# A mixture-of-experts router whose first seven steps are interleaved with the last seven steps of the attention before it

### What is the reference?

```python
h = layer_norm_g(patches @ W_mlp + b_mlp)          # 64 images x 36 tokens, width 256
h = layernorm(h + attention(h) @ w_o)              # 16 heads of 16; softmax(q k^T / 4 + decay + causal) v per image
# mixture of experts on T = 2304 tokens, 64 experts in 8 groups, 6 chosen per token
shared = silu(x @ sg_w.T) * (x @ su_w.T) @ sd_w.T
scores = sigmoid(x @ gate_w.T) + gate_bias         # best 4 groups, then top 6
routed = sum over the chosen experts of w * (silu(x @ eg) * (x @ eu)) @ ed
out = layernorm(h + shared + routed)
```

### What does the change do?

On ACT, DVE, PE and POOL the attention walk stops after step 31 (`hold=True`), and the attention functions of steps 32 to 38 are put ahead of, or between, the router's functions of its steps 0 to 6. On SP the walk stops too; the first two router tiles are loaded right after it, and in router step t the store of attended pair 25 + t is followed by the load of tile t + 1. Because both stages now use the same PSUM banks in the same steps, PE gets waits that order the two uses. A scratch buffer and one expanded-key buffer change places, so that the router may write `acc`.

```diff
--- before.py
+++ after.py
@@ -42,6 +42,8 @@
 TRI = 3
 GROUPS = -(-HEADS // TRI)
 SETUP = PAIRS
+LAST = IMAGES // 2
+OPEN = 2 * PAIRS
 VW = DH + 1
 ROWS_AT_ONCE = 2
 PACK = HALF // ROWS_AT_ONCE
@@ -244,12 +246,11 @@
         vs, _n = carve(_n, [A_SLOTS, D], "u n")
         hTs, _n = carve(_n, [A_SLOTS, DC, P], "u c n")
         assert _n <= SHARED_W
-        kexp0, _n = carve(2 * PACK * CT, [2, PACK, CT], "a h t")
+        kexp1, _n = carve(0, [2, PACK, CT], "a h t")
+        kexp0, _n = carve(_n, [2, PACK, CT], "a h t")
         vrep, _n = carve(_n, [PAIRS, 2, D], "r i d")
         vbd, _n = carve(_n, [PAIRS, 2, HEADS, VW], "r i h w")
         assert _n <= SHARED_W
-        tmp, _n = carve(0, [4, CT], "n t")
-        assert _n <= 2 * PACK * CT
         sc = sb("sc", [P, 2, HEADS, SEQ])
         mx = sb("mx", [P, 2, HEADS])
         pr = sb("pr", [P, 4, GROUPS * TRI * SEQ])
@@ -279,7 +280,8 @@
         desti = sb("desti", [P, 2, TOPK], U32)
         ids = sb("ids", [P, TILES, TOPK], U32)
         acc = sb("acc", [P, TILES, D])
-        kexp = [kexp0, acc[:, :, :].rearrange("p t d -> p (t d)")[:, 0:2 * PACK * CT].rearrange("p (a h t) -> p a h t", a=2, h=PACK)]
+        kexp = [kexp0, kexp1]
+        tmp = acc[:, :, :].rearrange("p t d -> p (t d)")[:, 0:4 * CT].rearrange("p (n t) -> p n t", n=4)
 
         tb = sb("tb", [P, 6, EXPERTS])
         tb2 = sb("tb2", [P, 6, 2, EXPERTS])
@@ -324,10 +326,18 @@
 
             return (TILES - u + E_SLOTS - 1) // E_SLOTS
 
+        def last_pair(step, behind):
+
+            def late(t, n, u):
+                k = t + behind if isinstance(t, int) else IMAGES
+                if k < IMAGES // 2:
+                    step(k, k // (2 * PAIRS), k % (2 * PAIRS))
+            return late
+
         def walk_pairs(eng, steps, before=()):
 
 
-            walk(eng, IMAGES // 2, steps, 2 * PAIRS, before=before)
+            walk(eng, IMAGES // 2, steps, 2 * PAIRS, before=before, hold=True)
 
         def table_rows(s):
             return table[0:1, s * 2 * T_COLS:(s + 1) * 2 * T_COLS] if isinstance(s, int) else table[0:1, bass.ds(s * 2 * T_COLS, 2 * T_COLS)]
@@ -387,8 +397,8 @@
 
 
             def load_c(t, n, u):
-                if isinstance(t, int) and t < 2:
-                    pairs = -(-(t + 1) * P // (2 * SEQ))
+                if isinstance(t, int) and t <= OPEN:
+                    pairs = -(-(t + 1) * P // (2 * SEQ)) if t < OPEN else LAST
                     for k in range(min(4, pairs)):
                         sp.wait_ge(a_stored[k], 32 * -(-(pairs - k) // 4))
                 wait(sp, S["a_turned"], t - 1)
@@ -396,22 +406,16 @@
                 wait(sp, S["r_sum"], t - 1)
                 sp.dma_start(hi[:, u, :], rows_of(h_dram, t)).then_inc(h_in[u], 16)
 
-            def store_last(t, n, u):
-                if isinstance(t, int) and t == IMAGES // 2 - 1:
-                    load_c(0, 0, 0)
-                    load_c(1, 0, 1)
-                store_a(t, n, u)
-
-            walk_pairs(sp, [(load_v, 0), (store_last, SETUP + 3), (set_pads, 0)])
+            walk_pairs(sp, [(load_v, 0), (store_a, SETUP + 3), (set_pads, 0)])
             sp.dma_start(sent[SPARE:SPARE + P, :], xe[:, 0, 0, :]).then_inc(S["pads_out"], 16)
-            for u in range(4):
-                sp.wait_ge(a_stored[u], 16 * 2 * CHUNKS * PAIRS // 4)
-
-            def load_rest(t, n, u):
-                if not isinstance(t, int) or t >= 2:
-                    load_c(t, n, u)
-
-            walk(sp, TILES, [(load_rest, 0)])
+            load_c(0, 0, 0)
+            load_c(1, 0, 1)
+
+            def load_next(t, n, u):
+                if not isinstance(t, int) or 1 <= t < TILES - 1:
+                    load_c(t + 1, n + u, 1 - u)
+
+            walk(sp, TILES - 1, [(last_pair(store_a, LAST - SETUP - 3), 0), (load_next, 0)], peel=OPEN)
 
 
             sp.wait_ge(S["slots_set"], 1)
@@ -529,7 +533,7 @@
                     pool.indirect_dma_start(sent, bass.IndirectOffsetOnAxis(ap=desti[:, u, j:j + 1], axis=0),
                                             dsp[:, u, j, :], None).then_inc(rows_sent[u], 16)
 
-            walk(pool, TILES, [(power("r_var", "r_rstd", ve, rs), 1), (send, 5)])
+            walk(pool, TILES, [(last_pair(shift, LAST - SETUP), 0), (last_pair(mask_v, LAST - SETUP), 0), (power("r_var", "r_rstd", ve, rs), 1), (send, 5)], peel=OPEN)
 
 
             def send_y(s, v, u):
@@ -650,7 +654,8 @@
                 row = acc[:, bass.ds(t, 1), :] if not isinstance(t, int) else acc[:, t:t + 1, :]
                 act.activation(dsp[:, u, :, 0:D], row.to_broadcast([P, TOPK, D]), ACT.Copy).then_inc(S["h2_copied"], 1)
 
-            walk(act, TILES, [(h2T_out, 2), (aT_out, 0), (keep_h2, 2), (gate_out, 2), (shared_silu, 3), (copy_h2, 4)])
+            walk(act, TILES, [(last_pair(pT_out, LAST - SETUP - 2), 0), (h2T_out, 2), (aT_out, 0), (keep_h2, 2), (gate_out, 2), (last_pair(exps, LAST - SETUP), 0),
+                              (shared_silu, 3), (copy_h2, 4)], peel=OPEN)
 
 
 
@@ -783,8 +788,6 @@
                     return
                 mul, done, out = (("k_mul", "k_rot", krot[:, :]), ("q_mul", "q_rot", qT[:, u // PAIRS, 0, :]))[r - 1]
                 part = tmp[:, 2 * (r - 1):2 * r, :]
-                if isinstance(t, int) and c == 0:
-                    dve.wait_ge(S["x_stats"], 2 * TILES)
                 wait(dve, S[done], c)
                 for k, table in enumerate(("cos", "sin")):
                     dve.tensor_tensor(images(part[:, k, :]), images(banks[k][:, 0:CT]), per_image(const[table]), ALU.mult).then_inc(S[mul], 1)
@@ -1032,7 +1035,7 @@
 
             dve.wait_ge(S["counts_start"], 1)
             dve.wait_ge(S["ids_made"], 1)
-            walk(dve, TILES, [(r_sum, 1), (add_bias, 3), (r_start, 1), (group_max, 3), (r_aggr, 1), (group_top, 3), (r_eps, 1),
+            walk(dve, TILES, [(last_pair(soft, LAST - SETUP), 0), (last_pair(divide, LAST - SETUP - 3), 0), (r_sum, 1), (add_bias, 3), (r_start, 1), (group_max, 3), (r_aggr, 1), (group_top, 3), (r_eps, 1),
                               (count, 4), (group_index, 3), (shared_add, 6), (table_rows_out, 5), (group_equal, 3), (place_all, 4), (group_mask, 3),
                               (r_norm, 1), (mask_scores, 3), (place_chosen, 4), (top, 3), (shared_multiply, 4), (top_index, 3),
                               (place_sum, 4), (top_sum, 3), (top_equal, 3), (top_eps, 3), (table_tiles, 4), (finish_rows, 4), (table_columns, 4), (choose, 3), (top_inverse, 3)])
@@ -1167,6 +1170,9 @@
             def turn(t, n, u):
                 pe.wait_ge(S["exped"], t + 1)
                 wait(pe, S["pT_out"], t)
+                if isinstance(t, int) and t > LAST - 4:
+                    pe.wait_ge(S["h2T_out"], t - LAST + 4)
+                    pe.wait_ge(S["gate_sig"], t - LAST + 4)
                 for g in range(GROUPS):
                     w = TRI * SEQ
                     b, k = (2, g) if g < 4 else (3, g - 4)
@@ -1177,6 +1183,8 @@
                 pe.wait_ge(S["pT_out"], t + 1)
                 pe.wait_ge(S["v_masked"], t + 1)
                 wait(pe, S["attended"], t - 1)
+                if isinstance(t, int) and t > LAST - 3:
+                    pe.wait_ge(S["counted"], t - LAST + 3)
                 for g in range(GROUPS):
                     heads = min(TRI, HEADS - TRI * g)
                     k = heads * SEQ
@@ -1192,8 +1200,7 @@
 
 
             pe.wait_ge(S["late_in"], 16 * 4)
-            pe.wait_ge(S["attended"], CHUNKS * PAIRS)
-            pe.wait_ge(S["biased"], CHUNKS * PAIRS)
+            pe.wait_ge(S["q_mul"], 2 * CHUNKS)
 
             def turn_a(t, n, u):
                 pe.wait_ge(a_in[u], 16 * (n + 1))
@@ -1212,6 +1219,8 @@
             def turn_h2(t, n, u):
                 pe.wait_ge(S["h2_ready"], t + 1)
                 wait(pe, S["h2T_out"], t)
+                if isinstance(t, int) and t < 4:
+                    pe.wait_ge(S["pT_out"], LAST - 3 + t)
                 for c in range(DC):
                     last = pe.transpose(banks[2][:, c * P:(c + 1) * P], h2[:, u, c * P:(c + 1) * P], ident)
                 last.then_inc(S["h2_turned"], 1)
@@ -1227,6 +1236,8 @@
 
                 pe.wait_ge(S["chosen"], t + 1)
                 wait(pe, S["counted"], t - 1)
+                if isinstance(t, int) and t < 4:
+                    pe.wait_ge(S["attended"], LAST - 3 + t)
                 pe.matmul(banks[4 + u][:, 0:EXPERTS], const["before"], chosen[:, u, :], start=True, stop=True)
                 pe.matmul(banks[4 + u][:, EXPERTS:2 * EXPERTS], const["ones"], chosen[:, u, :], start=True, stop=True).then_inc(S["ranked"], 1)
 
@@ -1234,6 +1245,8 @@
             def shared_up(t, n, u):
                 pe.wait_ge(S["h2T_out"], t + 1)
                 wait(pe, S["sh_act"], t)
+                if isinstance(t, int) and t == 0:
+                    pe.wait_ge(S["biased"], LAST)
                 for part in range(2 * SHARED // P):
                     for c in range(DC):
```

(2 more changed lines are left out.)

### Where does the old version spend its time?

The page is one execution under the profiler, slowest core; times in us unless marked ns, Lnnn a source line. Parts: engine busy times, 40 slices in busy tenths (PEclk is TensorE's granted clock), DMA queues, the critical chain, the costliest instruction groups (busy, mean ns, idle before and its releaser), DMA issues.

```text
span 742.0 us, 18079 instructions
## 1 busy us (share of the span) xinstructions
PE 631.5 (85%) x4372; PEld 524.6 (71%) x4373; DVE 447.1 (60%) x1611; ACT 302.4 (41%) x634; POOL 421.6 (57%) x495
## 2 busy tenths in 40 slices
PE   6999899999878677777339989899999999995685
PEld 5788667877757565556228878788888888884453
DVE  3966378888749688778724445444545454453474
ACT  0122455655537666665203333334334343331022
POOL 2766366676713777777732555555555465556222
PEclk9999999999969899998769999999999999998799
DMA  7997267555542433432335686766776655552894
GB/s 269 355 307 222 72 178 183 147 142 147 145 116 78 127 123 122 134 114 94 107 117 138 184 288 183 220 205 186 242 219 189 201 163 159 167 160 97 302 399 190
DMA packets 85817, 133.36 MB, mean 180 GB/s; under 512 B 13584, under 2 KB 65040, under 8 KB 85776
## 3 DMA queue, kind: packets, MB, share of 16 engines
q1 hardware_dynamic: 64560, 88.96, 41.0%
q0 software_dynamic: 13440, 36.83, 13.4%
q10 hardware_dynamic: 7776, 7.08, 2.8%
HBM read 134.21 MB, written 54.83 MB: 255 GB/s over the span
## 4 chain that ended last, share of the span: by engine, by line
PE 40%; SPq 20%; issue 19%; POOL 6%; DVE 6%; ACT 4%; DMA 3%; ACTq 1%; DVEq 0%; POOLq 0%
PE bank L1298 8%; SPq L433 6%; SPq L425 6%; PE bank L1143 5%; PE bank L1100 5%; SPq L104 5%; PE bank L1239 4%; PE bank L1314 4%; POOL dispatched_rows L529 3%; POOL rs L480 2%; PE bank L1185 2%; PE bank L1276 2%; ACT dsp L651 2%; PE bank L1118 2%; PE bank L1162 2%
## 5 line engine op out<-in xcount | busy, mean ns | idle before, releaser
L539 POOL DMA_INDIRECT expert_rows<-shared,ids x172 | 164.9, 959 | 139.6 <-DVE shared L1059 108.7
L1298 PE MATMUL bank<-shared,pr 128*128 x688 | 164.0, 382 | 0.0
L1298 PEld LDWEIGHTS bank<-shared,pr 128*128 128x128 f32 x688 | 125.0, 192 | 13.7
L1049 DVE TENSOR_SCALAR kept_ids<-xe,lowest,cst 128x1 uint32<-128x1 uint32 x172 | 39.1, 269 | 157.2 <-ACT pr L666 149.6
L529 POOL DMA_INDIRECT dispatched_rows<-dsp,desti x108 | 106.1, 983 | 32.8 <-issue 32.8
L480 POOL TENSOR_TENSOR rs<-ve,minus_half 128x1 f32<-128x1 f32 x72 | 44.7, 623 | 95.5 <-DVE ve L732 94.1
L660 ACT ACTIVATE pr<-bank 128x512 f32<-128x512 f32 x86 | 51.4, 597 | 99.8 <-PE bank L1276 98.9
L1314 PE MATMUL bank<-shared,pr 128*128 x344 | 88.4, 380 | 0.0
L666 ACT ACTIVATE pr<-bank 128x256 f32<-128x256 f32 x86 | 33.0, 383 | 99.6 <-PE bank L1298 99.6
L1276 PE MATMUL bank<-cst,xe 128*128 128x128 f32 x344 | 53.3, 278 | 16.7 <-DMA xe<-dispatched_rows 16.6
L1276 PEld LDWEIGHTS bank<-cst,xe 128*128 128x128 f32 x344 | 42.1, 143 | 29.6 <-issue 13.6
(11 more groups left out here) (168 smaller groups left out, 1164.6 us busy)
## 6 DMA issues: line engine op xcount, KB each, us to landing
shared<-w_moe SPq DMA_DIRECT2D x172, 384.0 KB
xe<-dispatched_rows SPq DMA_DIRECT2D x172, 129.0 KB
shared<-expert_rows SPq DMA_DIRECT2D x18, 768.0 KB, 6.2
dispatched_rows<-xe SPq DMA_DIRECT2D x65, 129.0 KB, 2.9
shared<-patches_t SPq DMA_DIRECT2D x18, 384.0 KB, 5.0
shared<-patches SPq DMA_DIRECT2D x18, 384.0 KB, 5.5
shared<-v_rows SPq DMA_DIRECT2D x96, 72.0 KB
expert_rows<-shared,ids POOLq DMA_INDIRECT x172
```

What stands on the lines that cost most here:

```text
L539: pool.indirect_dma_start(ys, bass.IndirectOffsetOnAxis(ap=ids2[:, u, i:i + 1], axis=0), ye[:, u, i, :], None).then_inc(y_sent[u], 16)
L1298: last = pe.matmul(banks[2 + u % 2][:, i * 2 * INTER:(i + 1) * 2 * INTER], xeT[:, u % 2, i, c, :], w[:, c * 2 * INTER:(c + 1) * 2 * INTER] ...
```

### How fast was the old version?

| what | value |
|---|---|
| time, median of 3 runs | 746.09 us (744.53 to 746.82) |
| time of the profiled execution | 743.87 us, span 742.0 us |
| busy share of the span | PE 85%, DVE 60%, POOL 57%, ACT 41% |
| chain that ended last | PE 40%, SP queue 20%, issue 19%, POOL 6%, DVE 6% |
| first scores of pair 28 (step 32 of the attention) | 191.64 us |
| last division of the attention (DVE L818) | 209.99 us |
| router's transposes of attended rows (PE L1202) | 212.0 to 329.8 us |
| router's indirect sends (POOL L529, 108 of them) | 234.9 to 379.2 us, 960 ns each |

### Faster or slower?

The kernel now needs 0.8% more time.

The changed kernel takes 753.41 us (median of 20 runs), the kernel before 747.12 us (median of 20): a ratio of 1.008, 95% interval 1.0061 to 1.0098. It is slower by 6.3 us. The profiled execution has a span of 749.8 us, 7.8 us above that of before.

A forecast was written before the change was run, and what follows sets the result against it. SP's lagging queue was taken to decide where the change acts, with later sends paced by POOL. The terms -5.4 + 7 + 1 gave about +2.5 us, hence 748.5 us, range 740.5 to 756.

The forecast's parts named there:

- the earlier start: Router step 0: tile 0 asked for ahead of SP's twelve stores, so the step starts 5.4 us earlier.
- The ask: SP's queue after its attention steps: tile 0 asked for at about 204.3 us, router step 0 starting at 206.6.
- PE waiting 12 us in place of the drain: PE after the attend of pair 25: waits some 12 us for tile 0, in which it used to drain.
- The moved work: Router steps 0 to 4: about 9 us of drain work on PE, 2 us into idle time, some 7 us added.
- One microsecond for table loads: Router's head: perhaps 1 us more for ScalarE's table loads between exponential and sigmoid.
- The rest: After the router's head: follows the sends, paced by POOL at about 8 us a tile, and just shifts.
- The rival: Router's head: attention work hides in waits, PE's clock rises, first send 5.4 us earlier, 740.5 us; faster by over 0.3%: 0.22.

### Why was the prediction right in direction and short in size?

The forecast was 748.5 us in a range of 740.5 to 756, with slower the likeliest outcome. Measured were 753.41 us after and 747.12 before, slower by 0.8%. The loss was put at 2.5 us and was 6.3.

**The main cause.** SP, which issues every load and store here in one list, is some 11 us behind the other engines when the attention ends: its padding stores of step 31 go out at 201.75 us, when PE began step 32 at 190.51. The change put PE's wait for router tile 0 ahead of the rest of the attention in PE's list, but left the load behind SP's attention steps. So PE stood 14.28 us for tile 0 (192.81 to 207.09 us), in the stretch in which the kernel before does the drain, and then had the drain's work to do inside the router's head. From the transpose of tile 0 to that of tile 5 it took 32.9 us instead of 20.6; the earlier start gave back 4.9. The runs show that it is the late rows together with interleaving, and no fault of interleaving as such: with only the loads of tiles 0 and 1 issued in attention step 15, the changed kernel took 745.8 us instead of 753.4; with only 16 padding stores taken out of SP's attention steps, which brought the load forward by 6.8 us, 745.0; with both, 736.2 and in a second comparison 738.3, which is 1.3% and 1.1% below the kernel before.

**The ask, said to come at 204.3 us, and router step 0 at 206.6.** This held: 203.43 and 207.09. The load took 3.7 us from its issue to the transpose, rather than the 2.3 read from the kernel before. The gain of the earlier start was 4.9 us, for a forecast of 5.4, but with some luck: 1.1 us of it is a head start that the execution after the change has already at the scores of pair 28 (190.51 against 191.64 us), and had before the attention began. Counted from there the gain is 3.7 us, and the longer load is what is missing.

A rule of the Trainium skill, "DMA: Bandwidth & Descriptors", section "Rules for kernel authors", is to issue a transfer early, compute, and wait for it late, so that its fixed cost overlaps with work. The trace with the loads of tiles 0 and 1 in attention step 15 agrees: PE no longer waited for tile 0, where it had stood 14.28 us, and the kernel took 7.6 us less. What was overlapped is for the greater part not the load itself, 3.7 us, but the issuing engine's backlog, in which early must be reckoned.

**PE waiting 12 us in place of the drain.** Right: 14.28 us. The prediction read this from two rows of different engines, SP's padding stores of step 31 at 202.8 us beside PE's scores of step 32 at 191.6 us. No single engine's row shows it; from 192.8 to 207.1 us PE is busy for 11.1 of 14.3 us in the kernel before.

**The moved work, put at 7 us net.** This is the step that was mis-sized. The prediction took 9 us of PE's work at full clock, for three scores, four turns and four attends, and let 2 us of it vanish in idle time. Measured, from the transpose of tile 0 to that of tile 5, PE's busy time grew by 10.3 us (17.8 to 28.1), and its idle time did not shrink but grew by 1.9 us (2.8 to 4.7), so the stretch grew by 12.2.

The count was short by one turn and one attend: five of each stand there. The fifth of each (0.68 and 1.00 us) run from 236.99 us, ahead of tile 5 in PE's list, and the first send waits behind them: DVE's division at 238.95 and its sum at 239.29, then POOL's operation at 240.77, for which POOL had stood 8.55 us, then the send at 241.72.

Nothing was hidden on balance. The traces show the attention's work ahead of the next link of the router's chain, and not in its gaps: the router's sum of tile 0 starts 3.9 us behind the end of its projection, for 0.2 us before, with the scores, turn, attend and division of the attention in between. No run put the attention's functions behind the router's in the lists, so how much that order costs is not shown.

The clock took about as much as it gave. Behind the long wait the granted clock was 0.5 from 207.1 to 212.5 us, the lower of its two levels (1.2 against 2.4 GHz); there the first scores took 1.23 us and the first turn 1.22, against 0.71 and 0.72 ahead of the wait at a clock of 1.0, so 1.0 us more. The router's own projections of these five steps took 7.0 us instead of 7.9, at a granted clock of 0.76 instead of 0.57 in steps 0 and 1 and of 0.92 instead of 0.88 in steps 2 to 4.

**One microsecond for table loads.** Short too. PE waited 2.6 us in three steps for ScalarE to empty the bank that both stages share. ScalarE was late because the exponential, put between sigmoid and SiLU, needed function tables loaded at 1.28 us each, three loads more than before in all (its instruction count is 637 against 634). In steps 2 and 3 the chain of waits now passes through five such loads, from 219.55 to 230.06 us; before it passed through one. PE's 2.6 us stand inside the 12.2; its wait of 1.0 us for DVE's choice of experts was gone. No run took the shared bank or the loads away alone, so their share is read from the trace and not tested.

**The rest, said to follow the sends and just shift.** Right: from first to last send 144.3 us before and 144.6 after. The sum was -5.4 + 7 + 1 = +2.6; by the trace it is -4.9 + 12.2 = +7.4 at router step 5, 6.8 at the first send and 7.8 at the end of the span, for 6.3 in the medians.

**The rival, 740.5 us, if the work hid in waits.** It did not happen in the changed kernel. With the rows on time the same interleaving did gain: with the two loads in attention step 15 and the 16 padding stores moved, the stretch from the scores of pair 28 to the first send took 37.6 us instead of 43.3, and 38.0 in a second trace. Relieving SP gives a part of this without interleaving: the kernel before with the same two edits took 40.1 us there and 743.4 in all, 5.1 us more than the interleaved one beside it.

What stays open: how the 5.1 us split, since only 2.1 to 2.5 us of them show up to the first send, and tile 2 still came late in both kernels (waits of 2.57 us interleaved, 2.53 us not); and how much another order of the lists, or banks that are not shared, would give back.

### What carries over to other kernels?

Before interleaving the head of one stage with the tail of another, look at the queue of the engine that issues the loads, not only at the engines that compute: if it is still busy with the first stage, the first wait of the second stage, put into an in-order list, stops both. Ask for the first tiles well ahead, or thin that queue, and do it together with the interleaving; here each edit alone just made up the loss, and the two together gained 1.1% to 1.3%. Size moved work by the busy time that it takes, count every piece that stands ahead of the event which ends the stretch (here the first send), and count none as hidden unless its place in the list is in a gap.

### What did the runs show of the hardware?

A lagging queue has a second cost besides late loads: stores that free a buffer come late too. In the changed kernel with the loads of tiles 0 and 1 issued in attention step 15, DVE stood 1.87 us for a slot to be stored, and through it PE 2.72 us.

Where the attention ends, SP's issues start 0.46 to 0.59 us apart, seven to a pair, so a step of SP takes 3.7 us or more. The backlog builds up before the drain: in the kernel before, from step 14 to step 31, SP's padding stores come 3.95 us apart on average and DVE's divisions 3.56, so that SP is 3.9 us behind at step 14 and 10.5 at step 31. The drain adds to it, as its steps take the other engines some 2.3 us, while SP has three whole steps left when PE begins step 32.
